# Long attention: the reciprocal as a per-partition scalar or as a broadcast tensor on GpSimd

## The chip, the cores and the metric

The kernel runs on one core of a Trainium2 chip. The metric is the device time of one execution in microseconds (us). Before the change two runs took 1417.88 and 1424.76 us, with a median of 1421.32. The engines are named as in the profile: PE (TensorE, with its weight loads as PEld), DVE (VectorE), ACT (ScalarE), POOL (GpSimd) and SP (SyncE, which issues DMAs).

## The reference

The input has 8 sequences of 512 tokens with 128 features. Four layers follow each other, each with a layer norm ahead of it and a residual sum behind it: a causal attention (called a), a mixture of 8 experts of which each token takes 2, a causal attention with 16 heads (called b, the long one), and the same mixture of experts again. The change concerns attention b:

```python
q = jnp.einsum('qdh,bcd->bhcq', Q, x) * sq
k = jnp.einsum('qdh,bcd->bhcq', K, x) * sq
v = jnp.einsum('vdh,bcd->bhcv', V, x) * sv
att = jnp.einsum('bhcq,bhCq->bhcC', q, k) / d_query
att = jnp.where(causal, att, -jnp.inf)
p = jax.nn.softmax(att, axis=-1)
y = jnp.einsum('bhcC,bhCv->bhcv', p, v)
z = jnp.einsum('dvh,bhcv->bcd', W, y) * (math.sqrt(d_embed / d_value) / num_heads)
```

The softmax divides the exponentials of each row by their sum. All is in float32.

## The kernel before

The kernel is a chain of blocks: preparation, attention a, the experts, attention b (function `attention_b`), the experts again. Within a block every engine has its own program, in an order written out by hand, and engines meet at semaphores only.

Attention b treats 8 sequences times 16 heads = 128 units, numbered u. All engines loop over the same slots u, and each slot does a different step for several heads. For head u a tile of queries i (0 to 3, 128 queries each) has 128, 256, 384 or 512 live keys, since the attention is causal.

The steps for one head, in the order in which data flows:
- SP copies the projected queries and keys into the stack (`stacked`, lines 1470 to 1478).
- PE makes the scores (`scores`, line 1560) and adds the mask (line 444).
- DVE takes the negated row maxima (line 452); ACT makes the exponentials into the buffer `probs[u % 2]` and their row sums (line 460), in the order tiles 1, 0, 2, 3.
- DVE takes the reciprocals of the four row sums at once into `recip`, 128 x 4 (line 1746), when all four exponentials of the head and the scaling of the head before are done.
- POOL waits for the reciprocals (line 1509) and multiplies each tile of `probs` in place by its reciprocal (line 1512): four instructions of 128 to 512 columns, each of which raises `probs_done`.
- In slot u + 1 PE waits for `probs_done` (line 1613), and transposes the ten 128 x 128 blocks of the head into three PSUM banks of the ring (`head_transpose`, line 400). In PE's program this stands behind the products of the head before (`products`, line 469).
- ACT and DVE split the transposed banks into a high and a low part (`head_transposed_hi` and `head_transposed_lo`, lines 329 and 335). ACT does the first bank of head u - 1 ahead of the last exponential of head u; DVE does the first bank ahead of the reciprocal of head u.
- In slot u + 2 PE multiplies by the values (line 469). ACT and DVE bring the result into `y` (lines 1673 and 1752).
- For each pair of heads ACT makes `y_hi` (line 1650), POOL the rest `y_lo` (line 1517), and PE the output projection (`output`).

POOL has a few other jobs in the same loop: the sum of the two experts' rows for a coming sequence (line 1495), reciprocal roots for the norms (line 375), and the indirect DMAs that scatter the routed rows of a sequence that is done (`route_scatter`, line 669). They stand before or behind the scaling of a slot, and POOL runs them in order.

Of the kernel before, what the change touches and what calls it, by code (L numbers as in the profile page):

```python
# [7 lines left out]
ALU = mybir.AluOpType  # L8
# [3 lines left out]
P = 128  # L12
# [358 lines left out]
def rstd(nc, pool, g, m, b):  # L371

    pool.wait_ge(m.veps_done, b + 1)
    wait(pool, m.applied, b * QT)
    nc.gpsimd.tensor_tensor(m.rstd[:], m.veps[:], g.minus_half[:], ALU.pow).then_inc(m.rstd_done, 1)
# [176 lines left out]
def route_dest(nc, pool, g, rt, b):  # L552

    rows_free(pool, rt, b)
    nc.gpsimd.tensor_copy(rt.rows[b % rt.buffers][:].bitcast(I32)[:, :, :, DEST], g.dest[:, b]).then_inc(rt.dest_set, 1)
# [105 lines left out]
def route_scatter(nc, pool, g, rt, b, j):  # L661

    rows, slot = rt.rows[b % rt.buffers], rt.slot[b % rt.buffers]
    if j == 0:
        pool.wait_ge(rt.doubled, b + 1)
        pool.wait_ge(rt.dest_set, b + 1)
        pool.wait_ge(rt.placing, b * 5 + 5)
        pool.wait_ge(rt.slot_done, b + 1)
    nc.gpsimd.indirect_dma_start(out=g.x_sorted, out_offset=bass.IndirectOffsetOnAxis(slot[:, j:j + 1], 0),
                                 in_=rows[:, j // QT, j % QT, :], in_offset=None).then_inc(rt.scattered[b % 2], 16)  # L670
# [688 lines left out]
def attention_b(nc, g, pl):  # L1359
# [22 lines left out]
    def coming(u, h):  # L1382

        return u // NH + 1 if u % NH == h and 0 <= u // NH < NB - 1 else None

    def leaving(u, h):

        return u // NH - 1 if u % NH == h and 0 < u // NH <= NB else None

    def pair_behind(u, lag):  # L1390

        return (u - lag) // 2 if alive(u - lag) and (u - lag) % 2 == 0 else None
# [15 lines left out]
    with ExitStack() as ctx:  # L1408
# [16 lines left out]
        recip = sb("recip", [P, QT], F32)  # L1425
# [11 lines left out]
        probs_done = sem("probs_done")  # L1437
# [22 lines left out]
        @block.sync  # L1460
        def _(sp):
            def rows_of(b):
                wait(sp, yc_added, b)
                if b:
                    ring_filled(sp, rg, ("xn", b - 1))
                for i in range(NK):
                    rows = g.y_rows[i * CAP + b * T:i * CAP + b * T + T, :].rearrange("(t p) d -> p t d", p=P)
                    sp.dma_start(yc[i][:], rows).then_inc(yc_in, 16)

            def stacked(u):  # L1470
                pair, half = divmod(u, 2)
                rows = qk[half * KD:half * KD + KD].bitcast(F32)
                to = stack[half][:].bitcast(F32)
                sp.wait_ge(rg.lo_done, rg.lo["k", pair])
                wait(sp, sc.s_full, (u - 1) * len(S_GROUPS))
                sp.dma_start(to[0:KD, :, :], rows[:, 0:3, :]).then_inc(stack_in[half], 16)
                sp.dma_start(to[KD:P, 0, :], rows[:, 3, :]).then_inc(stack_in[half], 16)
                sp.dma_start(to[KD:P, 1:3, :], rows[:, 1:3, :]).then_inc(stack_in[half], 16)

            rows_of(0)  # L1480
            for u in range(NU):
                stacked(u)
                if u == 0:
                    rows_of(1)
                b, h = divmod(u, NH)
                if h == NH // 2 and b + 2 < NB:
                    rows_of(b + 2)
            for used in g.spent:
                sp.sem_clear(used)

        @block.gpsimd
        def _(pool):
            def summed(b):
                pool.wait_ge(yc_in, (b + 1) * NK * 16)
                nc.gpsimd.tensor_tensor(yc[0][:], yc[0][:], yc[1][:], ALU.add).then_inc(yc_summed, 1)

            summed(0)
            rstd(nc, pool, g, n, 0)
            for u in slots:
                if coming(u, SUMMED) is not None:  # L1500
                    summed(coming(u, SUMMED))
                if coming(u, SEEN) is not None:
                    rstd(nc, pool, g, n, coming(u, SEEN))
                if leaving(u, MEANT) is not None:
                    rstd(nc, pool, g, rt.m, leaving(u, MEANT))
                if leaving(u, DOUBLED) is not None:
                    route_dest(nc, pool, g, rt, leaving(u, DOUBLED))
                if alive(u):
                    pool.wait_ge(recip_done, u + 1)
                    for i in range(QT):  # L1510
                        part = probs[u % 2][:, P_AT[i]:P_AT[i] + (i + 1) * P]
                        nc.gpsimd.tensor_tensor(part, part, recip[:, i:i + 1].to_broadcast([P, (i + 1) * P]),  # L1512
                                                ALU.mult).then_inc(probs_done, 1)
                p = pair_behind(u, 3)
                if p is not None:
                    pool.wait_ge(y_hi_done, p + 1)
                    nc.gpsimd.tensor_tensor(y_parts[1][:], y[:], y_parts[0][:].bitcast(F32),
                                            ALU.subtract).then_inc(y_lo_done, 1)
                sent, j = divmod(u - NH - SENT, NH)
                if 0 <= sent < NB and j < NK * QT:  # L1520
                    route_scatter(nc, pool, g, rt, sent, j)
            for j in range(1, NK * QT):
                route_scatter(nc, pool, g, rt, NB - 1, j)
# [315 lines left out]
```

## Time and profile before

| | before |
|---|---|
| median of 2 runs | 1421.32 us (1417.88 to 1424.76) |
| the profiled execution: its span | 1445.9 us, 28214 instructions |
| long attention, lines of the change | from 411.2 to 1209.5 us |
| mean granted clock of PE, whole span | 0.931 |

The profiled execution is a run of its own; its span, from its first to its last instruction, is 24.6 us longer than the median of the two timed runs. Durations below come from that one execution. Busy time counts what an engine executes, not its waits. Matmuls are pipelined, so that neighbouring rows of PE overlap, and spans on POOL are rough.

### The profile page before, as it was taken

The numbers are of one execution on the slowest core, as the hardware profiler recorded it, in microseconds if no ns is written. First come the engines' busy times: TensorE is split into PE (matmuls) and PEld (weight loads), VectorE is DVE, ScalarE is ACT, GpSimd is POOL, SyncE is SP. The second block draws the span as 40 slices with busy tenths as digits, with TensorE's granted clock in tenths as the row PEclk, the third lists the DMA queues.
The fourth block names the chain that finished last, engine by engine and source line by source line (L and its number), as shares of the span: only waits on it lengthen the run. The fifth ranks groups of instructions, "written<-read, shape, count | busy, mean of one in ns | idle before, by whom it ended". The sixth has DMA issues, their size and how long they took to land. (4 is left out here: it accounts for less than half of the span.)

```text
span 1445.9 us, 28214 instructions
## 1 busy us (share of the span) xinstructions
PE 1221.9 (85%) x7969; PEld 1032.5 (71%) x7969; DVE 1097.5 (76%) x2819; ACT 945.4 (65%) x2522; POOL 759.4 (53%) x949
## 2 busy tenths in 40 slices
PE   4887539999279999999999999999999995399991
PEld 3777539999267777777777777777777774399991
DVE  5875637777268898888888888888988885377773
ACT  3554424444168888889889888888888895244440
POOL 2253634444245555675675775765766756244443
PEclk9987659999689999999999999999999998599996
DMA  9981112221156556555565565565655651122216
GB/s 284 344 110 40 36 41 63 62 60 50 31 133 147 132 132 138 122 138 133 132 157 132 132 143 120 130 149 132 142 133 122 140 121 45 32 62 61 60 51 179
DMA packets 122659, 165.16 MB, mean 114 GB/s; under 512 B 40164, under 2 KB 84079, under 8 KB 122512
## 3 DMA queue, kind: packets, MB, share of 16 engines
q1 hardware_dynamic: 109648, 144.34, 42.4%
q0 software_dynamic: 8640, 16.93, 3.8%
q10 hardware_dynamic: 4224, 2.10, 0.5%
q8 instruction: 72, 1.18, 0.4%
q14 instruction: 75, 0.61, 0.1%
HBM read 26.59 MB, written 36.96 MB: 44 GB/s over the span
## 5 line engine op out<-in xcount | busy, mean ns | idle before, releaser
L1512 POOL TENSOR_TENSOR b_probs<-b_probs,b_recip 128x128 f32<-128x128 f32 (+3 forms) x512 | 352.2, 717 | 295.1 <-DVE b_recip L1746 295.1
L335 DVE TENSOR_TENSOR b_pt_lo<-b_ring,b_pt_hi 128x512 fp32r<-128x512 f32 (+1 forms) x384 | 229.7, 599 | 98.9 <-ACT b_pt_hi L329 96.2
L460 ACT ACTIVATE b_probs<-b_s_bank,b_neg_max 128x256 f32<-128x256 f32 (+3 forms) x512 | 266.6, 532 | 47.2 <-DVE b_neg_max L452 46.9
L1350 POOL DMA_INDIRECT y_rows<-f_y_sb,f_dest x142 | 139.2, 980 | 193.2 <-DVE f_y_sb L1323 186.0
L452 DVE TENSOR_REDUCE b_neg_max<-b_s_bank 128x1 f32<-128x256 f32 (+3 forms) x512 | 219.1, 478 | 11.8 <-PE b_s_bank L444 11.8
L1560 PE MATMUL b_s_bank<-b_stack 128*128 128x256 f32 (+3 forms) x1024 | 211.3, 340 | 18.2 <-DMA b_stack<-b_qk 9.5
L329 ACT ACTIVATE b_pt_hi<-b_ring 128x512 fp32r<-128x512 f32 (+1 forms) x384 | 205.2, 535 | 9.2 <-PE b_ring L400 4.7
L400 PE MATMUL b_ring<-ident,b_probs 128*128 128x128 f32 x1280 | 182.5, 280 | 21.6 <-DVE b_qk L335 19.1
L1293 ACT ACTIVATE f_hid_hi<-f_hid_bank 128x384 fp32r<-128x384 f32 x142 | 69.8, 491 | 161.0 <-PE f_hid_bank L1246 139.7
L469 PE MATMUL b_pv_bank<-b_pt_hi,b_v 128*128 128x512 f32 (+3 forms) x512 | 158.5, 321 | 16.9 <-DVE b_pt_lo L335 16.9
L400 PEld LDWEIGHTS b_ring<-ident,b_probs 128*128 128x128 f32 x1280 | 135.8, 141 | 43.8 <-DVE b_qk L335 32.5
L1560 PEld LDWEIGHTS b_s_bank<-b_stack 128*128 128x128 f32 x1024 | 140.3, 192 | 36.3 <-ACT b_probs L460 15.7
L469 PE MATMUL b_pv_bank<-b_pt_lo,b_v 128*128 128x512 f32 (+3 forms) x512 | 145.6, 322 | 0.0
L469 PEld LDWEIGHTS b_pv_bank<-b_pt_hi,b_v 128*128 128x128 f32 x512 | 96.2, 188 | 42.9 <-DVE b_pt_lo L335 34.8
L1329 DVE TENSOR_TENSOR f_hid_lo<-f_hid_bank,f_hid_hi 128x384 fp32r<-128x384 f32 x142 | 79.2, 558 | 62.0 <-ACT f_hid_hi L1293 62.0
L1258 PE MATMUL f_y_bank<-w,f_hid_hi 128*128 x426 | 116.3, 341 | 3.7 <-DVE f_y_sb L1323 2.9
L460 ACT ACTIVATION_READ_ACCUMULATOR b_probs<-b_s_bank,b_neg_max 128x1 f32 x512 | 108.1, 211 | 0.0
L469 PEld LDWEIGHTS b_pv_bank<-b_pt_lo,b_v 128*128 128x128 f32 x512 | 96.4, 188 | 7.8
L1258 PEld LDWEIGHTS f_y_bank<-w,f_hid_hi 128*128 128x128 f32 x426 | 79.9, 188 | 26.0 <-issue 21.8
L1260 PE MATMUL f_y_bank<-w,f_hid_lo 128*128 x426 | 94.9, 223 | 0.0
L329 ACT ACTIVATE b_qk<-b_ring 128x512 fp32r<-128x512 f32 x128 | 71.6, 595 | 33.6 <-DMA b_stack<-b_qk 23.6
L1752 DVE TENSOR_TENSOR b_y<-b_pv_bank,b_y 64x512 f32<-64x512 f32 x128 | 87.4, 683 | 4.2 <-ACT b_y L1673 2.2
(307 smaller groups left out, 3003.9 us busy)
## 6 DMA issues: line engine op xcount, KB each, us to landing
b_stack<-b_qk SPq DMA_DIRECT2D x128, 384.0 KB, 5.0
b_stack<-b_qk SPq DMA_DIRECT2D x128, 256.0 KB, 4.9
x_sorted<-a_blank SPq DMA_DIRECT2D x64, 260.0 KB
b_stack<-b_qk SPq DMA_DIRECT2D x128, 128.0 KB, 5.0
f_xs<-x_sorted SPq DMA_DIRECT2D x142, 65.0 KB
b_yc<-y_rows SPq DMA_DIRECT2D x16, 256.0 KB
f_yc<-y_rows SPq DMA_DIRECT2D x16, 256.0 KB, 4.8
y_rows<-f_y_sb,f_dest POOLq DMA_INDIRECT x142
```

The lines of the kernel that those rows point to most:

```text
L329: nc.scalar.activation(dst, src(rg.of(key)), ACT.Copy).then_inc(rg.hi_done, 1)
L335: nc.vector.tensor_tensor(dst, src(rg.of(key)), hi.bitcast(F32), ALU.subtract).then_inc(rg.lo_done, 1)
L400: last = nc.tensor.transpose(rg.of(keys[k])[:, to:to + P], probs[:, P_AT[i] + j * P:P_AT[i] + j * P + P], ident[:])
L452: nc.vector.tensor_reduce(sc.neg_max[:, i:i + 1], s_tile(sc, i), AX.X, ALU.max, negate=True).then_inc(sc.max_done, 1)
L460: nc.scalar.activation(probs[:, P_AT[i]:P_AT[i] + (i + 1) * P], s_tile(sc, i), ACT.Exp, bias=sc.neg_max[:, i:i + 1], accum_out=sums[:, i:i ...
L469: last = nc.tensor.matmul(pv_bank[:, j * P:T], v_at(j), pt[part][:, PT_AT[j]:PT_AT[j] + T - j * P], start=(j == 0 and part == 0), stop=(j ...
L1258: nc.tensor.matmul(y_bank[:, 0:2 * P], hi[:, c * P:c * P + P], w3[:, bass.ds(at, 2 * P)], start=c == 0, stop=False)
L1260: last = nc.tensor.matmul(y_bank[:, 0:P], lo[:, c * P:c * P + P], w3[:, bass.ds(at, P)], start=False, stop=c == HC - 1)
L1350: nc.gpsimd.indirect_dma_start(out=g.y_rows, out_offset=bass.IndirectOffsetOnAxis(dest[:, i:i + 1], 0), in_=y_sb[i % NY][:], in_offset=Non ...
L1512: nc.gpsimd.tensor_tensor(part, part, recip[:, i:i + 1].to_broadcast([P, (i + 1) * P]), ALU.mult).then_inc(probs_done, 1)
L1560: nc.tensor.matmul(s_tile(sc, i), stack[u % 2][:, 0, i * P:i * P + P], stack[u % 2][:, part, 0:(i + 1) * P], start=(i == S_GROUPS[group][0 ...
L1752: nc.vector.tensor_tensor(y[row:row + KD, :], pv_bank[0:KD, :], y[row:row + KD, :], ALU.add).then_inc(y_done, 1)
```

## The change

The multiplication of each tile of probabilities by the reciprocals has so far two tensors as inputs: the tile, and one column of `recip`, broadcast along the free dimension to the tile's shape. After the change the column is the instruction's per-partition scalar operand instead. Values, tiles, order, waits and signals stay.

```diff
                     pool.wait_ge(recip_done, u + 1)
                     for i in range(QT):
                         part = probs[u % 2][:, P_AT[i]:P_AT[i] + (i + 1) * P]
-                        nc.gpsimd.tensor_tensor(part, part, recip[:, i:i + 1].to_broadcast([P, (i + 1) * P]),
-                                                ALU.mult).then_inc(probs_done, 1)
+                        nc.gpsimd.tensor_scalar(part, part, recip[:, i:i + 1], None, ALU.mult).then_inc(probs_done, 1)
```

## Rows read from the trace of the kernel before

**Rows 1.** The page's first part: busy us, share of the span, instructions.
```profile
PE 1221.9 (85%) x7969; PEld 1032.5 (71%) x7969; DVE 1097.5 (76%) x2819; ACT 945.4 (65%) x2522; POOL 759.4 (53%) x949
```

**Rows 2.** The stretches: length, busy us and instructions per engine, granted clock, DMA share.
```profile
600.00:800.00 200.00, 188.01 (x1208) 152.28 (x1209) 173.91 (x403) 173.47 (x468) 130.24 (x166) 1.00 0.59 135
```

**Rows 3.** The waits from 450 to 1200 us: who waited for whom.
```profile
POOL b_probs L1512 <- DVE b_recip L1746: 251.7, 106, 4.2
DVE b_pt_lo L335 <- ACT b_pt_hi L329: 88.4, 187, 1.2
ACT b_probs L460 <- DVE b_neg_max L452: 44.4, 45, 1.5
...
PE b_ring L400 <- DVE b_qk L335: 18.5, 35, 1.1
```

**Rows 4.** Line 1512: shortest, median, longest (ns), first and last start; its waiters.
```profile
L1512 POOL TENSOR_TENSOR b_probs<-b_probs,b_recip x512: 389/716/1044, 411.2 to 1209.5; 128x128 f32<-128x128 f32 x43, 128x512 f32<-128x512 f32 x43, 128x384 f32<-128x384 f32 x43, 128x256 f32<-128x256 f32 x42
...
  PEld b_ring L400: 0.4, 1
  PE b_ring L400: 0.2, 1
```

**Rows 5.** POOL's groups of instructions by shape, whole span.
```profile
L1512 POOL TENSOR_TENSOR b_probs<-b_probs,b_recip 128x512 f32<-128x512 f32 x128 | 132.8, 1037 | 0.0
L1512 POOL TENSOR_TENSOR b_probs<-b_probs,b_recip 128x384 f32<-128x384 f32 x128 | 105.4, 824 | 0.0
L1517 POOL TENSOR_TENSOR b_y_lo<-b_y,b_y_hi 128x512 fp32r<-128x512 f32 x64 | 82.4, 1288 | 4.2 <-ACT b_y_hi L1650 4.1
L1512 POOL TENSOR_TENSOR b_probs<-b_probs,b_recip 128x256 f32<-128x256 f32 x128 | 78.1, 610 | 0.0
...
L1512 POOL TENSOR_TENSOR b_probs<-b_probs,b_recip 128x128 f32<-128x128 f32 x128 | 50.8, 397 | 295.1 <-DVE b_recip L1746 295.1
...
L375 POOL TENSOR_TENSOR b_n_rstd<-b_n_veps,minus_half 128x4 f32<-128x4 f32 x8 | 8.3, 1038 | 11.7 <-DVE b_n_veps L368 11.7
...
L847 POOL TENSOR_TENSOR a_n_veps<-a_n_mv,eps 128x4 f32<-128x4 f32 x7 | 1.6, 235 | 48.1 <-DVE a_n_mv L1062 48.1
...
L842 POOL MEMSET a_blank<- 128x520 f32 x1 | 0.5, 532 | 5.5 <-POOLq L175 5.5
...
L244 POOL TENSOR_SCALAR_AFFINE_SELECT mask<-mask 128x256 bf16<-128x256 bf16 x1 | 0.4, 402 | 0.0
...
L241 POOL TENSOR_SCALAR_AFFINE_SELECT ident<-ident 128x128 f32<-128x128 f32 x1 | 0.3, 282 | 0.0
```

**Rows 6.** The timeline of four stretches of the long attention: start us, length us.
```profile
411.20 2.75 POOL L1512 TENSOR_TENSOR b_probs<-b_probs,b_recip 128x128 f32<-128x128 f32 x4 [25.78 <-DVE b_recip L1746]
...
414.00 1.10 PE L400 MATMUL b_ring<-ident,b_probs 128*128 128x128 f32 x8 [0.17 <-POOL b_probs L1512]
...
586.66 2.75 POOL L1512 TENSOR_TENSOR b_probs<-b_probs,b_recip 128x128 f32<-128x128 f32 x4 [3.83 <-DVE b_recip L1746]
...
589.34 0.28 PE L469 MATMUL b_pv_bank<-b_pt_lo,b_v 128*128 128x128 f32 x1
...
589.47 1.31 PE L400 MATMUL b_ring<-ident,b_probs 128*128 128x128 f32 x10
...
704.68 2.75 POOL L1512 TENSOR_TENSOR b_probs<-b_probs,b_recip 128x128 f32<-128x128 f32 x4 [2.71 <-DVE b_recip L1746]
...
708.85 1.08 POOL L669 DMA_INDIRECT x_sorted<-b_r_rows,b_r_slot  x1 [0.17 <-issue]
708.85 1.79 PE L400 MATMUL b_ring<-ident,b_probs 128*128 128x128 f32 x10
...
711.59 2.75 POOL L1512 TENSOR_TENSOR b_probs<-b_probs,b_recip 128x128 f32<-128x128 f32 x4 [1.66 <-DVE b_recip L1746]
...
1207.78 2.75 POOL L1512 TENSOR_TENSOR b_probs<-b_probs,b_recip 128x128 f32<-128x128 f32 x4 [2.70 <-DVE b_recip L1746]
...
1211.26 1.28 PE L400 MATMUL b_ring<-ident,b_probs 128*128 128x128 f32 x10
```

## The prediction

> **What bounds the kernel now.** I began with the busy shares of the engines: PE leads with 85%, POOL comes last with 53% [rows 1]. Such shares are means over several stages, so next came the stretches. The change touches line 1512 alone, which runs from 411.2 to 1209.5 us [rows 4], in the long attention; in a middle slice of it of 200 us PE is busy 188.0 and POOL 130.2, at a granted clock of 1.00 [rows 2]. The reader is to see that PE is nearly full there and that POOL has a third of its time free. The waits of this stage tell what ends last: POOL sits 251.7 us waiting for the reciprocal, DVE 88.4 for ScalarE's pt_hi, ScalarE 44.4 for the row maxima, PE 18.5 for DVE's split of q and k [rows 3]. No long wait has POOL as its releaser. Line 1512 itself confirms it: of all 128 heads one matmul waited 0.2 us and one weight load 0.4 us for it [rows 4].
>
> So POOL is off the path, but by how much? One head's four multiplications, from now on "the scale", take 2.75 us from the first start to the last end. The transposes of that head (line 400 on PE) must come after. The first head: 411.20 + 2.75 = 413.95, transposes at 414.00, margin 0.05. The last: 1207.78 + 2.75 = 1210.53, transposes at 1211.26, margin 0.73. A wide one: 704.68 + 2.75 = 707.43 against 708.85, margin 1.42. A narrow one: 586.66 + 2.75 = 589.41 against 589.47, 0.06, yet there PE was still running a product of the head before (589.34 for 0.28), so it lost nothing [rows 6]. Worked out in this way for all 128 heads, the margin has a mean of 0.90 us, it is below 0.6 in 46 heads, below 0.1 in 8, and never over 2.0. Heads follow each other every (1207.78 - 411.20) / 127 = 6.27 us. From the transposes at 708.85 the next scale starts 2.74 us later, at 711.59, since ScalarE splits the transposed block ahead of the last exponential, and the reciprocal comes behind that [rows 6]. So scale, margin and the way back form a ring of 6.27 us per head: a shorter scale only widens the margin, a longer one is free until the margin is used up and then is paid in full.
>
> **The change, part by part.** It removes the second tensor input of 512 POOL instructions and puts a per-partition scalar in its place. No wait, signal, order, DMA or other engine's instruction changes, and no queue is passed.
>
> The removed price: 1037 + 824 + 610 + 397 = 2868 ns per head (2.75 us in the ring, as neighbours overlap a little), a slope of (1037 - 397) / 384 = 1.67 ns per element and 183 ns fixed [rows 5].
>
> The added price is on no row: POOL runs no tensor_scalar in this kernel. From below: the nearest one-input rows are the affine selects, 282 ns for 128 elements and 402 for 256, so 0.94 ns per element [rows 5]; extended to 384 and 512 that gives 282 + 402 + 522 + 642 = 1848 ns per head, 1.0 us less than now. From above, with the shape kept: a multiplication by a full second tensor, 1288 ns for 512 elements, is (1288 - 183) / 512 = 2.16 ns per element, so 4 x 183 + 1280 x 2.16 = 3.49 us. Farther off: the operation itself can be dear on this engine. On 128x4 elements a pow takes 1038 ns and an add 235 [rows 5], 0.80 us more; four such surcharges add 3.2 us. I take 1.85 us, because an affine select is nearest in kind: one tensor in, one out, and arithmetic with a constant per partition. I keep 1.85 + 3.2 = 5.05 as the far end.
>
> As to the rate per element, the rows reach from 0.94 ns for one input over 1.67 for the broadcast form to 2.16 for two full inputs [rows 5]. The Trainium skill (GPSIMD Engine Reference, section "Performance pitfalls for Q7 kernels") speaks against a cheap form: where the operations of a loop body hang on each other, float32 work costs 4 cycles per element. At that page's 1.2 GHz this is an estimate of 3.3 ns per element, hence some 5.0 us for the new scale and a sum of about 173 us more, 1594; by the rows the sum is nil. No row here shows so slow a body, so this page moves no number below.
>
> What the 1.0 us per head is worth: POOL's busy time falls by 128 x 1.0 = 130 us, to about 630. Beside it lies PE's work, which waits for other engines. The next jobs in POOL's queue are the y_lo subtraction and the indirect DMAs; they can start earlier, but their readers come a slot or more later. The reciprocal's own wait for the earlier scale ended long before. On the path I find the first head's 0.4 us and at most 8 x 0.06. Sum: 0 to 1 us gained out of a span of 1445.9. The two runs have a median of 1421.3; the profiled span is 24.6 longer, and as the difference is nil I put the forecast at the median, **1421 us**, and its own range at 1412 to 1428 (runs 1417.9 to 1424.8, and a few us either way). Where the stall goes: the ring's margin grows to about 1.8 us, and what is late next is what is late now, DVE behind ScalarE.
>
> **Rivals.**
> - **The scalar form is dear on POOL, and the scale becomes the last thing the transposes wait for: slower.** For it: margins are thin, half of them below about 0.7 us; no row here has this form; the pow row shows a surcharge of 0.80 us per instruction. Against it: the affine selects, which show none. Price: for every head what the scale exceeds 2.75 us by, less that head's margin. At 3.49 us this sums to 16 us (1437, still within 2%). It decides from a scale of about 3.66 us, where the sum is 28 us. At 5.05 us it is 128 x (2.30 - 0.90) = 179, so 1600. With the surcharge on today's rate (5.97 us) 128 x 2.32 = 297, so 1718.
> - **The change saves nothing:** the new form costs 2.75 to 3.5 us. For it: the broadcast input is not a full input now. 1421 to 1437.
> - **The new operation's code is fetched.** The rows show 5.5 us in which a POOL memset waited for its own queue [rows 5]. Paid once at the first scale, for which PE waits already, that is 1421 + 5.5 = 1427. Paid at every change of operation it would be hundreds of us, but the change from the y_lo subtraction to an indirect DMA costs 0.17 us of idle time [rows 6], so I leave that out. The Trainium skill (the same page, section "Instruction dispatch") speaks of some 6 us for the first call of freshly loaded code; by it, too, the time would be 1427.
> - **Faster:** the earlier scale lets the transposes start earlier. If each of the 46 narrow heads gained the whole 1.0 us it would be 46 us, so 1375. Against it: PE is busy up to the transposes, and the waits name POOL for 0.6 us.
>
> **How the numbers follow.** Forecast 0.46; nothing saved 0.12; code fetched once 0.05; dear scalar form 0.34; faster 0.03. Within 2% (about 28 us, near what a measurement of this kernel tells from no change) are the first three, 0.63; slower 0.34; faster 0.03. The dear form keeps a third because its price has no row and the margin is thin. The range for 8 in 10 starts at 1412 and must reach into the dear form up to its price with the one-input rate, 1600: outside stay the faster case and about half of the dear one, 0.20.
>
> **What would show it.** Right: line 1512's four shapes near 282, 402, 522 and 642 ns, POOL busy near 630 us, POOL's wait for the reciprocal up by some 120 us, PE's waits unchanged. Wrong: the scale over 3.6 us, PE and its weight loads at line 400 waiting for line 1512, the period per head above 6.3 us; or a wait of 5 us on POOL's queue ahead of the first scale. The forecast falls most easily on the price of the one form that no row has.

## The result and the profile after

The changed kernel takes 1486.73 us (two runs, 1484.97 and 1488.49) against 1421.32 before: 65.4 us more, a ratio of 1.0455 with a 95% interval of 1.0385 to 1.0525. The forecast was 1421; the time lies in the range, in the case that was called "dear scalar form".

The page of the changed kernel, first the busy us of the engines, then two of its costliest groups (busy us, mean ns of one, idle us just before and what ended it):

```profile
PE 1226.8 (83%) x7969; PEld 1034.5 (70%) x7969; DVE 1099.3 (74%) x2819; ACT 951.3 (64%) x2522; POOL 956.5 (64%) x949
...
L1512 POOL TENSOR_SCALAR b_probs<-b_probs,b_recip 128x128 f32<-128x128 f32 (+3 forms) x512 | 546.2, 1082 | 180.5 <-DVE b_recip L1745 179.0
...
L400 PE MATMUL b_ring<-ident,b_probs 128*128 128x128 f32 x1280 | 186.4, 286 | 83.6 <-POOL b_probs L1512 77.8
```

Beside [rows 1] one number has moved: POOL went from 759.4 to 956.5 us. PE, DVE and ACT do the same work in the same busy time within 6 us. What is new stands in the last line: PE's transposes now wait for POOL's line 1512. The profiled execution before reached its first scale at 411.20 us and this one at 385.14, so times per head and the timed runs are compared below, and not the two spans. POOL's groups by shape, which answer to [rows 5]:

```profile
L1512 POOL TENSOR_SCALAR b_probs<-b_probs,b_recip 128x512 f32<-128x512 f32 x128 | 199.7, 1560 | 0.0
L1512 POOL TENSOR_SCALAR b_probs<-b_probs,b_recip 128x384 f32<-128x384 f32 x128 | 158.8, 1241 | 0.0
...
L1512 POOL TENSOR_SCALAR b_probs<-b_probs,b_recip 128x256 f32<-128x256 f32 x128 | 117.9, 921 | 0.0
...
L1512 POOL TENSOR_SCALAR b_probs<-b_probs,b_recip 128x128 f32<-128x128 f32 x128 | 77.7, 607 | 180.5 <-DVE b_recip L1745 179.0
```

The scalar form is not cheaper but dearer at every width: (1560 - 607) / 384 = 2.48 ns per element against 1.67, and 607 - 128 x 2.48 = 290 ns fixed against 183. The waiters of line 1512, which answer to [rows 4]:

```profile
  PEld b_ring L400: 94.4, 93
  PE b_ring L400: 77.8, 81
```

0.2 us in one matmul became 77.8 us in 81 for PE, and 0.4 us in one weight load became 94.4 us in 93. The timeline of the changed kernel (start us, length us), with the same two pairs that [rows 6] has for the kernel before:

```profile
385.14 4.28 POOL L1512 TENSOR_SCALAR b_probs<-b_probs,b_recip 128x128 f32<-128x128 f32 x4 [24.87 <-DVE b_recip L1745]
...
702.83 4.26 POOL L1512 TENSOR_SCALAR b_probs<-b_probs,b_recip 128x128 f32<-128x128 f32 x4 [2.33 <-DVE b_recip L1745]
...
707.15 1.64 PE L400 MATMUL b_ring<-ident,b_probs 128*128 128x128 f32 x10
...
709.14 0.18 DVE L1745 RECIPROCAL b_recip<-b_sums 128x4 f32<-128x4 f32 x1
...
709.65 4.28 POOL L1512 TENSOR_SCALAR b_probs<-b_probs,b_recip 128x128 f32<-128x128 f32 x4
...
713.99 1.31 PE L400 MATMUL b_ring<-ident,b_probs 128*128 128x128 f32 x10 [1.01 <-POOL b_probs L1512]
...
1245.28 4.26 POOL L1512 TENSOR_SCALAR b_probs<-b_probs,b_recip 128x128 f32<-128x128 f32 x4 [2.32 <-DVE b_recip L1745]
```

These lines show the ring. The scale ends at 709.65 + 4.28 = 713.93, the transposes start 0.06 later. Over all 128 heads the scale is 4.27 us (2.75 before), the margin 0.08 (0.90), the way from the transposes to the next scale 2.42 (2.62). The sum is 6.77, and the first and last scale say the same: (1245.28 - 385.14) / 127 = 6.77 us per head, 0.50 more than before. 0.50 x 127 = 64 us is the loss of the timed runs within 2 us. In the terms of the ring: 1.52 of scale, less 0.82 of margin used up, less 0.20 by which the way back is shorter. Why it is shorter was not tried; I take it that other stalls of the way back now lie beside the wait for the scale.

The other waits of the long attention, from 450 to 1240 us (us in total, times, longest), show how the delay goes round:

```profile
DVE b_pt_lo L335 <- ACT b_pt_hi L329: 141.2, 199, 2.7
POOL b_probs L1512 <- DVE b_recip L1745: 135.3, 79, 2.3
...
PE b_ring L400 <- POOL b_probs L1512: 70.1, 75, 1.4
ACT b_pt_hi L329 <- PE b_ring L400: 69.5, 74, 1.5
```

The last of these waits in the kernel before, from 450 to 1200 us:

```profile
ACT b_pt_hi L329 <- PE b_ring L400: 2.9, 7, 0.5
```

POOL makes PE wait, PE makes ScalarE wait, ScalarE makes VectorE wait, and VectorE's reciprocal is late for POOL. POOL still has idle time (it is busy 614.6 of the 750 us from 450 to 1200); it is the delay in a ring that costs, not a full engine.

### The profile page after: what moved, and what is told of

It reads as the page before. It is cut to its first block and busy times, and to the rows that moved or that the text cites. A ratio compares the mean times of both kernels' runs of the same rounds, so it can differ in the third digit from the quotient of the medians.

```text
span 1483.2 us, 28214 instructions
## 1 busy us (share of the span) xinstructions
PE 1226.8 (83%) x7969; PEld 1034.5 (70%) x7969; DVE 1099.3 (74%) x2819; ACT 951.3 (64%) x2522; POOL 956.5 (64%) x949
## 5 line engine op out<-in xcount | busy, mean ns | idle before, releaser
L1512 POOL TENSOR_SCALAR b_probs<-b_probs,b_recip 128x128 f32<-128x128 f32 (+3 forms) x512 | 546.2, 1082 | 180.5 <-DVE b_recip L1745 179.0
L400 PE MATMUL b_ring<-ident,b_probs 128*128 128x128 f32 x1280 | 186.4, 286 | 83.6 <-POOL b_probs L1512 77.8
L400 PEld LDWEIGHTS b_ring<-ident,b_probs 128*128 128x128 f32 x1280 | 139.3, 143 | 117.1 <-POOL b_probs L1512 94.4
L1317 DVE SCALAR_TENSOR_TENSOR f_hidden<-f_act_gate,f_xs,f_up_bank 128x352 f32<-128x352 f32 x142 | 81.3, 572 | 4.9 <-ACT f_act_gate L1288 3.5
```

The lines of the kernel that those rows point to most:

```text
L400: last = nc.tensor.transpose(rg.of(keys[k])[:, to:to + P], probs[:, P_AT[i] + j * P:P_AT[i] + j * P + P], ident[:])
L1512: nc.gpsimd.tensor_scalar(part, part, recip[:, i:i + 1], None, ALU.mult).then_inc(probs_done, 1)
```

## The experiments

### Is it the form, or the company it runs in?

A kernel in which GpSimd works alone, six instructions in a row of each form (loops, signals and waits are left out here, and the line numbers stand behind each form):

```diff
+nc.gpsimd.tensor_tensor(places[:, r, 0:n], src[:, 0:n], col[:, 0:1].to_broadcast([P, n]), ALU.mult)   # line 45
+nc.gpsimd.tensor_tensor(places[:, r, 0:n], src[:, 0:n], two[:, 0:n], ALU.mult)                        # line 49
+nc.gpsimd.tensor_scalar(places[:, r, 0:n], src[:, 0:n], col[:, 0:1], None, ALU.mult)                  # line 53
+nc.gpsimd.tensor_scalar(places[:, r, 0:n], src[:, 0:n], 0.5, None, ALU.mult)                          # line 57
+nc.gpsimd.tensor_scalar(places[:, r, 0:n], src[:, 0:n], col[:, 0:1], 0.5, ALU.mult, ALU.add)          # line 61
+nc.gpsimd.tensor_copy(places[:, r, 0:n], src[:, 0:n])                                                 # line 65
+nc.gpsimd.tensor_scalar(places[:, r, 0:n], places[:, r, 0:n], col[:, 0:1], None, ALU.mult)            # line 69
```

> GpSimd alone: no other engine computes; it runs six instructions in a row of each of seven forms, at 128 and at 512 columns of float32 (this kernel leaves out the whole computation; only the lengths of its rows count). Theory A (the price belongs to the form itself): the per-partition scalar form takes about 607 ns at 128 and 1560 ns at 512 columns here too, as in the changed kernel, and the broadcast form 397 and 1037. Rival B (the other engines' traffic slows it in the kernel): here it takes under 400 and 750 ns, near the affine selects. Side question: if reading the scalar through a pointer is what costs, the immediate form is near 0.94 ns per element and the pointer form near 2.5; if it is the tensor_scalar routine, both are near 2.5, and the form with two operations is dearer still or equal.

POOL's groups of this kernel by shape (busy us, mean ns of one, idle before):

```profile
L53 POOL TENSOR_SCALAR places<-src,col 128x512 f32<-128x512 f32 x6 | 9.3, 1562 | 0.1
L69 POOL TENSOR_SCALAR places<-places,col 128x512 f32<-128x512 f32 x6 | 9.3, 1562 | 0.1
L57 POOL TENSOR_SCALAR places<-src 128x512 f32<-128x512 f32 x6 | 8.8, 1487 | 0.1
L49 POOL TENSOR_TENSOR places<-src,two 128x512 f32<-128x512 f32 x6 | 7.4, 1262 | 0.1
L45 POOL TENSOR_TENSOR places<-src,col 128x512 f32<-128x512 f32 x6 | 6.0, 1038 | 0.1
L61 POOL TENSOR_SCALAR places<-src,col 128x512 f32<-128x512 f32 x6 | 4.0, 692 | 0.1
L53 POOL TENSOR_SCALAR places<-src,col 128x128 f32<-128x128 f32 x6 | 3.5, 603 | 0.1
...
L65 POOL COPY places<-src 128x512 f32<-128x512 f32 x6 | 3.4, 613 | 0.1
...
L61 POOL TENSOR_SCALAR places<-src,col 128x128 f32<-128x128 f32 x6 | 2.1, 372 | 0.1
L65 POOL COPY places<-src 128x128 f32<-128x128 f32 x6 | 1.5, 292 | 0.1
```

Theory A holds: 603 and 1562 ns alone, 607 and 1560 in the kernel; the other engines have no part in it. Working in place (line 69) changes nothing. The pointer is not it either: a constant (line 57) saves only 75 ns at 512 columns. The surprise is line 61. The same instruction with a second operation, an addition, takes 692 ns, less than half of the one with a single operation. Its slope is (692 - 372) / 384 = 0.83 ns per element, and that of the copy (613 - 292) / 384 = 0.84.

### The pointer, in the kernel

```diff
-nc.gpsimd.tensor_scalar(part, part, recip[:, i:i + 1], None, ALU.mult).then_inc(probs_done, 1)
+nc.gpsimd.tensor_scalar(part, part, 1.0, None, ALU.mult).then_inc(probs_done, 1)
```

> The changed kernel with the constant 1.0 in place of the reciprocal column (the division of the softmax is left out; the wait for the reciprocal stays). If the pointer is what costs: the four instructions sum to under 2.9 us, the ring has its margin back, 1415 to 1428 us. If the routine costs the same with a constant: the scale stays near 4.27 us and the time at 1480 to 1492.

1464.43 us, a ratio of 1.0295 (1.0278 to 1.0312), 41 us above the kernel before, run beside it. Neither expectation holds: the four rows are 73 to 75 ns shorter each (1487 ns at 512 columns), the scale is 3.94 us, and the time lies between the two. A constant does not bring the form back under the broadcast one.

### The length alone, with the old form

```diff
+        pad = sb("pad", [P, 8, 14], F32)
...
                     pool.wait_ge(recip_done, u + 1)
+                    for n_pad in range(8):
+                        nc.gpsimd.tensor_tensor(pad[:, n_pad, :], g.ones[:, 0:14],
+                                                g.ones[:, 0:1].to_broadcast([P, 14]), ALU.mult)
```

> The kernel before, with its broadcast form, and eight small multiplications of 14 columns into an unused tile ahead of the four of each head (they add work that the result does not use). Each should take about 183 + 23 = 206 ns, so that the scale from the wait's end to its last signal grows by some 1.4 to 1.65 us, to 4.2 to 4.4. Theory A (only the length of the scale counts, through the ring): 1475 to 1500 us, the period per head at 6.7 to 6.9 us, and PE's transposes waiting for line 1512's end. Rival B (the scalar form slows the kernel in another way than by its length, for example by disturbing VectorE): 1415 to 1435, as the form is the old one.

1488.10 us, a ratio of 1.0461 (1.0443 to 1.0478), 64.6 us more. The timeline of this kernel:

```profile
705.57 1.40 POOL L1512 TENSOR_TENSOR b_pad<-ones 128x14 f32<-128x14 f32 x8 [2.30 <-DVE b_recip L1750]
...
706.93 2.75 POOL L1516 TENSOR_TENSOR b_probs<-b_probs,b_recip 128x128 f32<-128x128 f32 x4
```

From the first start to the last end that is 706.93 + 2.75 - 705.57 = 4.11 us, and the loss is that of the change. PE's transposes wait for this scale too, 49.3 us in 71 matmuls. So a scale of the old form costs as much when it is made nearly as long, and the runs give no sign that the scalar form harms in any other way than by its length. Length alone does not give the number, though: this scale is 0.16 us shorter than the changed one, but its margin (0.12 us) is 0.03 longer and its way back (2.54 us) 0.12 longer, so that the period is again 6.77 us. Why the way back is longer here stays open.

### Doses of the slow form

Tiles 2 and 3 alone in the scalar form, and in another kernel tiles 0 and 1 alone:

```diff
+                        if i >= 2:      # the other kernel: if i < 2
+                            nc.gpsimd.tensor_scalar(part, part, recip[:, i:i + 1], None, ALU.mult).then_inc(probs_done, 1)
+                        else:
                             nc.gpsimd.tensor_tensor(part, part, recip[:, i:i + 1].to_broadcast([P, (i + 1) * P]),
...
```

> The kernel before, with the scalar form for tiles 2 and 3 only: the scale is 2.75 + (1241 - 824) + (1560 - 1037) ns = 3.69 us. Theory A: by the margins of the profile before, 31 us at most are lost, and as the change as a whole lost 65 where the same count gives 84, 15 to 31 us: 1436 to 1452. A rival without margins (every us of the scale is paid from the start, in proportion to 65 us for 1.52 us): 40 us, 1461.

1452.70 us, a ratio of 1.0209 (1.0192 to 1.0226), 29 us more, within the 15 to 31 expected and not the 40 of a loss in proportion. The scale is 3.74 us.

> The kernel before, with the slow scalar form for tiles 0 and 1 only: the scale is 2.75 + (607 - 397) + (921 - 610) ns = 3.27 us, 0.52 more than before. Theory A (margins): 0.52 us is covered in nearly all heads, the count over the margins of the profile before gives 5 us: ratio 1.001 to 1.006. A rival in proportion to the scale's length (65 us for 1.52) gives 22 us, ratio 1.016.

1438.38 us, a ratio of 1.0104 (1.0089 to 1.0118), 16 us more. This is between the two: more than the 5 us that the margins were to let through, less than the 22 of proportion. The waits of this kernel from 450 to 1200 us:

```profile
PE b_ring L400 <- DVE b_qk L335: 25.2, 35, 1.7
...
PE b_ring L400 <- POOL b_probs L1515: 3.2, 9, 0.4
```

PE waits for POOL itself only 3.2 us in 9 matmuls; its wait for the split of q and k is 25.2 where [rows 3] has 18.5. Head by head the margins are no fixed numbers: the heads with even place in a sequence had 0.06 to 0.69 us (means over five sequences) and now have 0.06 to 0.30, while those with odd place fell too, in one place from 0.74 to 0.06. My reading is that a head that is held up starts the next scale later while PE's other work keeps its place, so that the loss eats into the next head's margin. This was read off two traces and not tested; part of the 16 us stays unexplained. With all doses in a row the losses are 16 us at a scale of 3.30, 29 at 3.74, 41 at 3.94, 65 at 4.27, where the sum over the margins of the profile before gives 6, 35, 52 and 84. The losses grow with the scale as that sum does, but it is 10 us too low at 3.30 and 6, 11 and 19 us too high beyond. The padded old form (65 us at 4.11) stands off this row.

### A second operation

```diff
-nc.gpsimd.tensor_scalar(part, part, recip[:, i:i + 1], None, ALU.mult).then_inc(probs_done, 1)
+nc.gpsimd.tensor_scalar(part, part, recip[:, i:i + 1], 0.0, ALU.mult, ALU.add).then_inc(probs_done, 1)
```

> The changed kernel with a second operation that changes nothing, plus 0.0. The four rows should be 372, 479, 585 and 692 ns, so the scale is about 2.0 us instead of 4.27, 0.75 under the broadcast form. Theory A (the ring, with its margin): 1418 to 1428 us, the time of the kernel before, as its ring had 0.9 us of margin already, and the margin grows to some 1.6. A rival in which every us of the scale is on the path would have it 0.75 x 128 = 96 us under the kernel before, 1328.

1422.19 us, a ratio of 0.9988 (0.9972 to 1.0005). POOL's groups of this kernel, and then the waiters of its line 1512:

```profile
L1512 POOL TENSOR_SCALAR b_probs<-b_probs,b_recip 128x512 f32<-128x512 f32 x128 | 88.6, 692 | 0.0
...
L1512 POOL TENSOR_SCALAR b_probs<-b_probs,b_recip 128x128 f32<-128x128 f32 x128 | 47.4, 370 | 353.0 <-DVE b_recip L1745 352.9
```

```profile
  PEld b_ring L400: 0.8, 1
  PE b_ring L400: 0.7, 1
```

This is the kernel that the prediction described (a scale of 1.85 us, a margin of about 1.8): the scale falls to 2.06 us, the margin grows to 1.57, the period stays at 6.27, and the time does not move. The second operation gives the whole loss back, but POOL was not what bounded the kernel before, so it brings nothing beyond.

### Which pairs of operations are fast?

GpSimd alone again. Of each instruction the scalars and operations are shown, with its line number; everything else is left out here:

```diff
+(col[:, 0:1], 0.0, ALU.mult, ALU.add)         # line 45
+(col[:, 0:1], 1.0, ALU.mult, ALU.mult)        # line 49
+(col[:, 0:1], col[:, 1:2], ALU.mult, ALU.add) # line 53
+(0.5, 0.0, ALU.mult, ALU.add)                 # line 57
+(col[:, 0:1], None, ALU.add)                  # line 61
+(col[:, 0:1], 0.0, ALU.mult, ALU.max)         # line 65
+(col[:, 0:1], 0.0, ALU.mult, ALU.bypass)      # line 69
```

> GpSimd alone once more, seven ways to write the scalar form, at 128 and 512 columns (this kernel leaves out the whole computation). In the first run alone the pointer form with one operation took 1562 ns at 512 columns and the form with two (times a pointer, plus a constant) 692. Theory A (with one operation the instruction takes a slow routine, with two arithmetic ones a fast one): every form with two arithmetic operations is near 370 and 690 ns, whatever the second one is and wherever its operands come from; one add alone is near 600 and 1560 as one multiplication alone. Rival B (only the pair of multiply and add has a fast routine): multiply and multiply, and multiply and max, are near 1490 to 1560 or above. An explicit bypass as second operation: slow by A if it is what a missing operation becomes.

POOL's groups at 512 columns:

```profile
L65 POOL TENSOR_SCALAR places<-src,col 128x512 f32<-128x512 f32 x6 | 11.9, 1995 | 0.1
L61 POOL TENSOR_SCALAR places<-src,col 128x512 f32<-128x512 f32 x6 | 9.3, 1564 | 0.1
L69 POOL TENSOR_SCALAR places<-src,col 128x512 f32<-128x512 f32 x6 | 9.3, 1566 | 0.1
L53 POOL TENSOR_SCALAR places<-src,col 128x512 f32<-128x512 f32 x6 | 4.5, 771 | 0.1
...
L45 POOL TENSOR_SCALAR places<-src,col 128x512 f32<-128x512 f32 x6 | 4.0, 695 | 0.1
L49 POOL TENSOR_SCALAR places<-src,col 128x512 f32<-128x512 f32 x6 | 4.0, 692 | 0.1
L57 POOL TENSOR_SCALAR places<-src 128x512 f32<-128x512 f32 x6 | 3.5, 620 | 0.1
```

Neither theory holds: not every pair is fast (multiply and max takes 1995 ns), and multiply and add is not the only pair that is (multiply and multiply takes 692). One operation and an explicit bypass cost the same. Six more:

```diff
+(col[:, 0:1], 1.0, ALU.add, ALU.mult)      # line 45
+(col[:, 0:1], 2.0, ALU.subtract, ALU.mult) # line 49
+(col[:, 0:1], 0.0, ALU.mult, ALU.subtract) # line 53
+(col[:, 0:1], 1.0, ALU.add, ALU.add)       # line 57
+(col[:, 0:1], None, ALU.max)               # line 61
+(0.0, 6.0, ALU.max, ALU.min)               # line 65
```

> GpSimd alone, the scalar form with six other choices of operations, at 128 and 512 columns (this kernel leaves out the whole computation). So far two operations out of multiply and add took 620 to 771 ns at 512 columns, multiply with max 1995, one operation 1490 to 1566. If the fast routine covers pairs of multiply, add and subtract: add-multiply, subtract-multiply, multiply-subtract and add-add are all under 800 ns, max alone is near 1560, max-min near 1900 to 2000. If it covers only pairs that start with a multiplication: add-multiply, subtract-multiply and add-add are near 1900.

```profile
L53 POOL TENSOR_SCALAR places<-src,col 128x512 f32<-128x512 f32 x6 | 11.9, 1999 | 0.1
L57 POOL TENSOR_SCALAR places<-src,col 128x512 f32<-128x512 f32 x6 | 11.9, 1998 | 0.1
L49 POOL TENSOR_SCALAR places<-src,col 128x512 f32<-128x512 f32 x6 | 11.9, 1998 | 0.1
L65 POOL TENSOR_SCALAR places<-src 128x512 f32<-128x512 f32 x6 | 11.5, 1915 | 0.5
L61 POOL TENSOR_SCALAR places<-src,col 128x512 f32<-128x512 f32 x6 | 9.2, 1559 | 0.1
...
L49 POOL TENSOR_SCALAR places<-src,col 128x128 f32<-128x128 f32 x6 | 4.2, 718 | 0.1
...
L45 POOL TENSOR_SCALAR places<-src,col 128x512 f32<-128x512 f32 x6 | 4.0, 692 | 0.1
```

Neither rule holds: add and multiply is fast, subtract and multiply, multiply and subtract, add and add are slow. Of the pairs that ran, multiply-add, multiply-multiply and add-multiply took 620 to 771 ns at 512 columns; five other pairs took 1915 to 1999, or 1566 with the bypass. The slow pairs cost (1998 - 718) / 384 = 3.33 ns per element, four times the 0.83 of multiply-add, and one operation alone 2.50, three times. What makes a pair fast these runs do not show.

### The same slow form, started earlier

VectorE takes the reciprocal of tiles 0 to 2 ahead of its first transposed bank, and GpSimd waits for the last one only at tile 3:

```diff
-                    pool.wait_ge(recip_done, u + 1)
+                    pool.wait_ge(recip_done, 2 * u + 1)
                     for i in range(QT):
+                        if i == 3:
+                            pool.wait_ge(recip_done, 2 * u + 2)
...
-                    wait(act, recip_done, u)
+                    wait(act, recip_done, 2 * u)
...
+                if alive(u):
+                    dve.wait_ge(sc.exp_done, u * QT + 3)
+                    wait(dve, probs_done, u * QT)
+                    nc.vector.reciprocal(recip[:, 0:3], sums[:, 0:3]).then_inc(recip_done, 1)
                 if alive(u - 1):
                     head_transposed_lo(nc, dve, rg, turns(u - 1), pt, 0)
                 if alive(u):
                     dve.wait_ge(sc.exp_done, u * QT + QT)
-                    wait(dve, probs_done, u * QT)
-                    nc.vector.reciprocal(recip[:], sums[:]).then_inc(recip_done, 1)
+                    nc.vector.reciprocal(recip[:, 3:4], sums[:, 3:4]).then_inc(recip_done, 1)
```

> The changed kernel with its slow scalar form kept, and the reciprocal split in two: VectorE takes that of tiles 0 to 2 before it splits the first transposed bank, that of tile 3 where it stood, so that GpSimd starts some 1.1 us earlier. Theory A (the scale counts as part of the ring, so an earlier start gives the time back): the period per head falls from 6.77 to 6.2 to 6.45 us, 1420 to 1445 us. Rival B (GpSimd's load itself or the scalar form disturbs the other engines): it stays at 1480 to 1492. The cost of the added VectorE instruction is about 0.16 us per head, 20 us at most if all of it were on the path.

1443.64 us, a ratio of 1.0143 (1.0116 to 1.0171). Its timeline:

```profile
706.90 0.17 DVE L1745 RECIPROCAL b_recip<-b_sums 128x3 f32<-128x3 f32 x1 [0.47 <-ACT b_probs L460]
...
707.80 4.27 POOL L1514 TENSOR_SCALAR b_probs<-b_probs,b_recip 128x128 f32<-128x128 f32 x4
...
708.06 0.16 DVE L1750 RECIPROCAL b_recip<-b_sums 128x1 f32<-128x1 f32 x1
```

The scale is as long as in the changed kernel (4.27 us) but starts before the last reciprocal; the period per head is 6.45 us and 43 of the 65 us are back. So it is the place of the scale in the ring that counts: the form as such is just as slow here. Some 20 us remain against the kernel before. PE still waits 18.2 us in 28 matmuls for line 1514; what the added reciprocal costs was not tried by itself.

### The time that the fast form frees

GpSimd takes the copy to y_hi from ScalarE, on top of the form with two operations:

```diff
                 if p is not None:
+                    pool.wait_ge(y_done, 2 * p + 2)
+                    wait(pool, z_full, p)
+                    nc.gpsimd.tensor_copy(y_parts[0][:], y[:]).then_inc(y_hi_done, 1)
                     pool.wait_ge(y_hi_done, p + 1)
...
-                p = pair_behind(u, 4)
-                if p is not None:
-                    act.wait_ge(y_done, 2 * p + 2)
-                    wait(act, z_full, p)
-                    nc.scalar.activation(y_parts[0][:], y[:], ACT.Copy).then_inc(y_hi_done, 1)
```

> The form with two operations, and with the time that it frees GpSimd takes over the copy to y_hi from ScalarE (633 ns there for each pair of heads, a copy of 512 columns took 613 ns on GpSimd alone). Theory: VectorE waits most for ScalarE in this stage (88 us of 750), and PE for VectorE, so that 64 x 0.63 = 40 us less on ScalarE give back a part, 5 to 25 us: 1398 to 1418. Rival: ScalarE has idle time where the copy stood, or PE's own work bounds the stage: 1418 to 1428. If y_lo, which now comes later behind the copy, is late for the output product: over 1428.

1422.09 us, a ratio of 0.9990 (0.9978 to 1.0001), as the rival had it. The waits from 450 to 1200 us of this kernel, and then one of the kernel with two operations and without this move:

```profile
DVE b_pt_lo L335 <- ACT b_pt_hi L329: 89.9, 187, 2.7
ACT b_qk L329 <- DMA b_stack<-b_qk: 48.0, 36, 2.6
```

```profile
ACT b_qk L329 <- DMA b_stack<-b_qk: 20.6, 27, 2.0
```

ScalarE now waits 48.0 us for the copies into the stack where it waited 20.6, so most of the 40 us that it was spared became a wait, and VectorE waits for it as before. The rival's other half, that PE's own work bounds the stage, was not tried. No version here beats both kernels by more than its interval.

## Why the prediction was wrong, by its steps

- **What bounds the kernel before:** POOL is off the path, as the prediction says; a scale shortened to 2.06 us left the time at a ratio of 0.9988. That PE is nearly full there is a reading of its busy time (188.0 of 200 us); which work bounds the stage was not tried.
- **The removed price** (2868 ns per head) held: the broadcast form takes 1038 ns at 512 columns alone too.
- **The added price** is the step that failed: "I take 1.85 us, because an affine select is nearest in kind". The four rows sum to 607 + 921 + 1241 + 1560 = 4329 ns, 4.27 us in the ring. The step took one tensor input less for a lower price, and let the row of another instruction stand for this one. The runs showed that with one operation the instruction takes 2.48 ns per element, while with a fitting second one it takes 0.83: the row of the affine select (0.94) was near the price of a form that the change does not use. A form with one operation, alone on GpSimd, has the same price (603 and 1562 ns), so the form itself is the cause.
- **The dear scalar form** was the case that came true, at 0.34. Its place was right: the scale is over 3.6 us, PE's transposes wait for line 1512, and the period is above 6.3 us. Its threshold, 2% from a scale of about 3.66 us, was near: 3.74 us cost a ratio of 1.0209 (1.0192 to 1.0226). That a longer scale "is free until the margin is used up and then is paid in full" held in part only: a scale of 3.30 us already cost 16 us where the count has 6. Its price was too high (1600 for a scale of 5.05 us) and had the wrong shape: no surcharge of 0.80 us per instruction, as the pow has, but 0.11 us fixed and half again the rate. At the measured scale of 4.27 us its own count gives 84 us and 1505; the runs showed 65.
- **The Trainium skill** (GPSIMD Engine Reference, section "Performance pitfalls for Q7 kernels") was put aside as having no row behind it. By its 4 cycles per element the estimate was 3.3 ns; the rows of the change have 2.48 ns, three cycles at that page's clock, between the estimate and the select. The slow pairs of operations come to 3.33 ns, but no run here shows that operations which hang on each other are the reason.
- **The code fetch:** nothing of it. The first scale's last row ends 4.28 us after its start like every other, and POOL waits ahead of it for the reciprocal (24.87 us), not for its own queue.
- **No saving, and the faster case:** the first fell with the price of the form. The second did not come even with the form with two operations: a scale 0.7 us shorter than before gained nothing.

## What to carry to other kernels

An instruction form that no row of the trace shows has no price until it has been run: measure it by itself first, in the very form that will be used. An engine that is 53% busy can stand, as here, 0.9 us per head from delaying its reader, so read the margin between its signal and that reader, head by head, before replacing its instruction. Where GpSimd scales a float32 tile by a per-partition scalar, a second operation that changes nothing (plus 0.0) made it 2.3 times as fast at 512 columns.

## What the runs showed of the hardware

GpSimd's scalar form with one multiplication, addition or maximum takes 600 to 607 ns at 128 and 1559 to 1564 at 512 columns of float32, with a constant in the pointer's place 1487 (multiplication alone tried). Multiply-add, multiply-multiply and add-multiply take 370 to 375 and 692 to 695 with one pointer; multiply-add takes 771 at 512 columns with two pointers and 620 with none; subtract-multiply, multiply-subtract, add-add and multiply-max 717 to 719 and 1995 to 1999; a copy 292 and 613. The Trainium skill (GPSIMD Engine Reference, section "When to use GPSIMD") has operations with one input at roughly line rate; the rows agree for the copy and the three fast pairs (0.83 ns per element, one cycle at that page's 1.2 GHz), and differ for a single operation (2.48 ns) and the slow pairs (3.33 ns), where the measurement decides. Why these are slow was not tried further.
